# Session scoring written out step by step, with three score stages in place of two

## The edit

The loop over steps 2 to 7 becomes ten steps written out, with every index and semaphore value a constant; SyncE's loop over the stores is written out as well. A third stage is laid over `turn_in` and `square`, which are no longer in use at that point. A stage is used by every third group of 5 blocks. SyncE now starts store m and only then waits for store m - 1 to land, so two stores may be under way. Two semaphore increments that nothing reads are gone.

```diff
+STAGES = 3
...
-        stage = view(2 * OG * OBW, [2, OG * OBW], F32, at=L * D)
...
+        turn_at = top[0]
         turn_in = view(2 * SG * P, [2, SG, P], F32)
         square = view(2 * RB * D, [2, RB, D], F32)
...
+        stage = [view(OG * OBW, [OG * OBW], F32, at=a) for a in (L * D, L * D + OG * OBW, turn_at)]
...
-            step(0, 0, False, None)
-            step(1, 1, True, None)
-            with eng.Fori(0, (ST - 2) // 2) as i:
-                step(2 * i + 2, 0, True, (i, 0))
-                step(2 * i + 3, 1, True, (i, 1))
-            step(ST, 0, True, (ST // 2 - 1, 0))
-            step(ST + 1, 1, False, (ST // 2 - 1, 1))
+            for t in range(ST + 2):
+                step(t, t % 2, 1 <= t <= ST, (t // 2 - 1, t % 2) if t >= 2 else None)
...
-            dst = stage[:, m % 2, (j % OG) * OBW:(j % OG) * OBW + w]
+            dst = stage[(2 * OG * i + m) % STAGES][:, (j % OG) * OBW:(j % OG) * OBW + w]
...
-            sp.sem_inc(s_free, 2)
-
-            def store_scores(c):
-                i, par = c
-                for q in range(OB // OG):
-                    m = OG * par + q
-                    j = q * OG + OG - 1
-                    n = OB * par + j
-
-                    sp.wait_ge(s_scev[0], OB * i + n // 2 + 2)
-                    sp.sem_inc(s_staged, 1)
-                    sp.wait_ge(s_scev[1], OB * i + (n + 1) // 2 + 1)
-                    sp.sem_inc(s_staged, 1)
+            sp.sem_inc(s_free, STAGES)
+
+            def landed(m):
+
+                sp.wait_ge(s_out[m % STAGES], 16 * (m // STAGES + 1))
+                sp.sem_inc(s_free, 1)
+
+            pieces = OB // OG
+            for t in range(ST):
+                for q in range(pieces):
+                    m = t * pieces + q
+                    n = OB * (t % 2) + q * OG + OG - 1
+
+                    sp.wait_ge(s_scev[0], OB * (t // 2) + n // 2 + 2)
+                    sp.wait_ge(s_scev[1], OB * (t // 2) + (n + 1) // 2 + 1)
                     w = min(OG * OBW, N - q * OG * OBW)
-                    sp.dma_start(out[bass.ds((2 * i + par) * P, P), q * OG * OBW:q * OG * OBW + w],
-                                 stage[:, m % 2, 0:w]).then_inc(s_out[m % 2], 16)
-                    sp.wait_ge(s_out[m % 2], 16 * (OG * i + m // 2 + 1))
-                    sp.sem_inc(s_free, 1)
-            with sp.Fori(0, ST // 2) as i:
-                store_scores((i, 0))
-                store_scores((i, 1))
+                    sp.dma_start(out[t * P:t * P + P, q * OG * OBW:q * OG * OBW + w],
+                                 stage[m % STAGES][:, 0:w]).then_inc(s_out[m % STAGES], 16)
+                    if m:
+                        landed(m - 1)
+            landed(ST * pieces - 1)
```

More of the change, by code:

```diff
@@ L178, in build @@
         beta = view(L, [L], F32)
+        stage = [view(OG * OBW, [OG * OBW], F32, at=a) for a in (L * D, L * D + OG * OBW, turn_at)]
+        assert turn_at + OG * OBW <= top[0] - (2 * SG * D + 2 * D + 4 * P + L)
         assert max(top[0], layers) <= WORDS
@@ L255, in build @@
         s_emb = sem("embeddings_in")
-        s_out = [sem(f"out_stored{n}") for n in range(2)]
+        s_out = [sem(f"out_stored{n}") for n in range(STAGES)]
         s_w, s_w2 = sem("weights_in"), sem("weights2_in")
@@ L302, in build @@
         s_free = sem("stage_free")
-        s_staged = sem("stage_full")
         h1 = nc.dram_tensor("h1_rows", [NBLK * P, D], F32, kind="Internal").ap()
```

## The program it belongs to

```python
for _ in range(LAYERS):
    h = jax.ops.segment_sum(adj_val[:, None] * h[adj_col], adj_row, num_segments=N)
    acc = acc + h
graph_item_embs = acc / (LAYERS + 1)
combined = graph_item_embs[items] + item_features[items]
seq_hidden = jnp.take_along_axis(combined, alias_inputs[..., None], axis=1)
...
nh = jnp.tanh(jnp.concatenate([pos_b, seq_hidden], axis=-1) @ w_1)
nh = jax.nn.sigmoid(nh @ glu1_w.T + glu1_b + (hs @ glu2_w.T)[:, None, :])
beta = nh @ w_2 * mask
sess_emb = jnp.sum(beta * seq_hidden, axis=1)
select = W_K * _l2norm(sess_emb)
scores = select @ _l2norm(graph_item_embs).T      # 1024 x 12501
```

## The kernel as it stood

| | |
|---|---|
| median of 3 runs | 4508.85 us (4504.44 to 4516.64) |
| the profiled execution | 4549.31 us, its span 4547.6 us |
| mean granted clock of TensorE over the span | 0.866 of full speed |
| busy over the span | PE 70%, VectorE (DVE) 75%, ScalarE (ACT) 34%, GpSimd (POOL) 63% |
| score stores | 32 of 1,280 KB, median 9.4 us from issue to landing; 8 of 1,130.5 KB, median 20.1 us |
| gathers of session rows | 400, median 12.0 us to landing |

### Its profile

How to read it: one execution, slowest core, us unless ns; L and a number is a source line. 1 busy time by engine, 2 the same in 40 slices (tenths; PEclk the granted TensorE clock), 3 DMA queues, 4 the chain that set the end, 5 groups by cost and what they waited for, 6 DMA issues and landing times.

```text
span 4547.6 us, 84478 instructions
## 1 busy us (share of the span) xinstructions
PE 3202.9 (70%) x20531; PEld 2744.1 (60%) x20532; DVE 3392.0 (75%) x10502; ACT 1531.2 (34%) x4534; POOL 2882.5 (63%) x2829
## 2 busy tenths in 40 slices
PE   4959957994998599665455655656666564669798
PEld 3849956884887499655455555555556553335454
DVE  7979987998898799765766876867758656446565
ACT  3949915970894299000000000000000004435453
POOL 2465774678277647777377767677777763766640
PEclk9979988997999799987777987978878877788889
DMA  0011120111012111242332212122222213898973
GB/s 9 0 28 36 49 55 15 40 49 44 19 49 51 30 27 49 61 106 53 95 92 53 52 48 52 46 52 53 53 52 53 52 48 78 51 100 129 114 122 146
DMA packets 150465, 263.01 MB, mean 58 GB/s; under 512 B 48559, under 2 KB 101086, under 8 KB 145086
## 3 DMA queue, kind: packets, MB, share of 16 engines
q0 software_dynamic: 88000, 180.40, 23.0%
q1 hardware_dynamic: 62206, 79.56, 4.9%
HBM read 195.73 MB, written 64.05 MB: 57 GB/s over the span
## 4 chain that ended last, share of the span: by engine, by line
DVE 27%; PE 23%; issue 20%; POOL 17%; DMA 7%; DVEq 6%; ACT 0%; SPq 0%; ACTq 0%; POOLq 0%
POOL arena L519 14%; PE ps_app L1058 11%; DVE arena L726 9%; DMA scores<-arena 5%; DVE arena L694 5%; POOL arena L535 3%; PE ps_val L1021 3%; DVE arena L586 3%; DVE arena L651 2%; PE ps_rank L996 2%; PE ps_idx L1018 2%; DVEq L694 2%; PE ps_app L1100 2%; DVE arena L656 2%; DVEq L700 2%
## 5 line engine op out<-in xcount | busy, mean ns | idle before, releaser
L1058 PE MATMUL ps_app<-arena 128*128 x11520 | 1725.7, 312 | 878.0 <-DVE arena L694 272.4
L1058 PEld LDWEIGHTS ps_app<-arena 128*128 128x128 f32 x11520 | 1603.0, 222 | 994.0 <-issue 991.9
L519 POOL DMA_INDIRECT arena<-in_emb,arena x1175 | 1286.2, 1095 | 636.5 <-issue 347.9
L726 DVE TENSOR_TENSOR arena<-arena,ps_app 128x256 f32 x2880 | 1196.7, 416 | 585.1 <-PE ps_app L1058 556.4
L519 POOL DMA_INDIRECT arena<-h_rows,arena x1175 | 1120.1, 953 | 450.4 <-issue 346.4
L694 DVE TENSOR_SCALAR arena<-iota_r,arena 128x256 f32<-128x256 f32 x2880 | 1205.8, 420 | 116.1 <-issue 104.4
L1201 ACT ACTIVATE arena<-arena 125x128 bf16<-125x128 bf16 x3360 | 1072.3, 569 | 109.5 <-DVE arena L649 108.9
L1225 ACT ACTIVATE arena<-arena 128x128 f32 x70 | 20.6, 296 | 1960.2 <-ACTq L1218 1958.9
L1021 PE MATMUL ps_val<-arena 125*128 125x288 bf16 x3600 | 642.2, 287 | 0.0
L535 POOL DMA_INDIRECT arena<-combined_rows,idx x400 | 389.6, 974 | 271.4 <-issue 117.4
L1018 PE MATMUL ps_idx<-arena 125*128 125x288 bf16 x2400 | 496.7, 288 | 27.5 <-ACT arena L1201 26.4
(11 more groups left out here) (181 smaller groups left out, 2298.8 us busy)
## 6 DMA issues: line engine op xcount, KB each, us to landing
scores<-arena SPq DMA_DIRECT2D x32, 1280.0 KB, 9.4
arena<-in_emb,arena POOLq DMA_INDIRECT x1175
arena<-h_rows,arena POOLq DMA_INDIRECT x1175
scores<-arena SPq DMA_DIRECT2D x8, 1130.5 KB, 20.1
arena<-combined_rows,idx POOLq DMA_INDIRECT x400, 12.0
h_rows<-arena SPq DMA_DIRECT2D x1, 6272.0 KB, 23.6
combined_rows<-arena SPq DMA_DIRECT2D x7, 896.0 KB, 8.6
arena<-in_emb SPq DMA_DIRECT2D x6, 896.0 KB
```

Source lines behind the costliest of these rows:

```text
L519: pool.indirect_dma_start(out=gath[:, at:at + D], out_offset=None, in_=table[:, :], in_offset=bass.IndirectOffsetOnAxis(ap=idx_s[:, TG0[k] ...
L726: ins = dve.tensor_tensor(part, part, ps_app[n][:, u, :], ALU.add)
L1058: ins = pe.matmul(ps_app[b][:, u, r * P:r * P + P], hot[:, b, u, r * P:r * P + P], gath[:, bass.ds(offs[u], D)], start=True, stop=True)
```

## Measured

Run time stayed within half a per cent, down by 0.27%.

| | us |
|---|---|
| kernel before, beside the changed one | 4514.27 (4502.06 to 4525.11, 18 runs) |
| changed kernel | 4500.81 (4492.79 to 4518.54, 18 runs) |
| ratio | 0.9973, 95% interval 0.9966 to 0.9981 |

The change is worth 13 us, between 9 and 15 us by the interval, and not 70. The profiled execution of the kernel before (4549.31 us) lies well above its median, that of the changed kernel (4506.33 us) near its own; so the two profiles are compared by the make-up of the session stage and not by their spans or by the whole length of a stage.

The account below looks back on a forecast made before the run. It took TensorE, at 66 us a step, as the bound: about 100 us of removable waits were cut to about 74 us, then to 70 us after slower gathers and shorter issue, giving 4440 us, between 4400 and 4475 us.

Parts of the forecast that it names:

- The turn of the loop: Between loop rounds: two stretches of issue on the chain of waits, 12.0 and 15.2 us; all 27 us to go.
- Constants in place of registers: In the written-out steps: constants shorten issue a little; no size given.
- The third stage: VectorE's 74.7 us and ScalarE's 27.0 us of waits for a stage's release: most of the 75 us to go.
- The floor: In the six steps: TensorE's 132 us a round, 66 us a step, not 78, limits the saving to about 74 us.
- a small deduction: DMA engines busy 0.88 and 0.93 of the first two rounds: two stores at once give part back through slower gathers.
- The start: The last 550 us or so: three loop rounds of 155, 156 and 159 us, 470 us, about 78 us a step.
- The other side: DMA engines the true limit, second store delays gathers and TensorE: steps about 80 us, kernel about 4520 us; slower 0.04.

Follow-up runs that it names:

- the short stores: Changed kernel, ids still clamped, storing only the first 512 of the 2560 columns of each stage: 4455.89 us, ratio 0.9858 to the kernel before.

## Review

### Why the prediction was wrong

The main cause of the outcome: while session rows are gathered the DMA engines set the pace, because 73% of the gathered places read one and the same row of the table. The change takes away waits, but not the work of those engines, so it gained 13 us (ratio 0.9973) of the forecast 70. With the ids spread over the table, and nothing else changed, the kernel before the change fell from 4546.79 to 4429.04 us, and the changed kernel came to 4426.84 us: with the cause removed the change gains nothing that can be told from zero. Before the first store is issued, 65 gathers alone took 89.5% of the DMA engines' time over 82 us; with spread ids 64 gathers took 20.6% over 80 us.

**The turn of the loop: 27 us forecast, all of it to go.** The two gaps of 12 and 15 us between rounds of the loop did go. But with the steps written out and only two stages, the waits of VectorE and ScalarE for a free stage did not fall: they were 166.9 us in one profiled execution and 111.7 us in another, against 101.7 us in the kernel before. In the first of these the engines came sooner to stores that landed no sooner (9.7 us in the median, against 9.4). The kernel as a whole gained 0.21% on one chip (interval 0.12 to 0.30%) and 0.05% on another (interval from 0.14% faster to 0.04% slower). The step that failed is to take a gap that lies on the chain of waits as time saved; the chain's next members were stores, and they held. Constants in place of registers, which were to shorten issue a little, did not show: GpSimd's issue time between two gathers is 0.30 us in both profiles.

**The third stage: most of VectorE's 75 us forecast to go.** VectorE's wait fell from 74.7 to 46.3 us, but ScalarE's rose from 27.0 to 45.3 us, and the waits of TensorE's matmuls for gathered rows from 4 to 24 us. The step that failed is to take a third stage as the end of this wait: what was short was the DMA engines' time, not places to write. The median store took 22.8 us in place of 9.4, 30 to 40 us on the chain. Two stores under way shared the rate of one: the middle pair of steps moved 120 GB/s, against 123 before. The changed kernel and the one with two stages and written-out steps differed by 4.8 us on one chip, with overlapping runs; so what the third stage is worth alone was not settled.

**The floor: 66 us a step, from TensorE's 132 busy us in a round.** This missed twice. The 132 us were no floor: they were read at a mean granted clock of 0.89, and with spread ids the steps took 64 us each, with TensorE busy 121 of 126 us at 0.99. And the real floor with clamped ids was the DMA engines, whose share of 0.93 stood in the trace of the kernel before and was entered as a small deduction; 0.93 of that round's 156 us are 145 us of their time for two steps, more than TensorE's 132. The six steps took 465 us in one profiled execution of the changed kernel and 470 us in another, 77 to 78 us a step, and not 66. The start was off as well: the six steps of the kernel before took 489 us and not 470, as the first of the three windows added up began 20 us into its round.

**The other side.** The prediction named the mechanism, DMA engines that are the true limit and gathers delayed by a second store, as the way in which the kernel might become slower. The mechanism was right: gathers landed after 14.8 us in the median in place of 12.0, and TensorE waited for them. That it would cost more than the change saves was wrong: in the profile the middle pair of steps grew from 156 to 166 us, 83 us a step, but the others shrank, and the kernel ended 13 us sooner in the timed runs.

What could have been read in the profile of the kernel before: the loop's middle round moved 123 GB/s at a DMA share of 0.93. These are the windows in which the gathers are nearly alone (the first store is issued at 3982.8 us) and in which they are over (last three columns: granted clock, DMA share, GB/s):

```profile
3900.00:3990.00 90.00, 72.46 (x282) 42.22 (x282) 52.30 (x174) 45.92 (x113) 68.66 (x71) 0.84 0.90 59
...
4460.00:4548.00 88.00, 73.59 (x227) 34.52 (x226) 42.97 (x108) 28.31 (x43) 0.00 (x0) 0.91 0.35 146
```

Gathers with hardly a store beside them keep the engines busy 0.90 of the time for 59 GB/s, and stores without gathers 0.35 of the time for 146 GB/s. It is the gathers that fill the engines, and a wait for such engines can't be bought off with buffers. Why the gathers are so slow these rows don't tell; the runs with spread ids do.

### What to carry to other kernels

A wait for a buffer is worth a further buffer only where the transfer behind it could run faster; compare GB/s with the DMA share in a stretch with the transfers in question and in one without, before counting the wait as a gain. Here, at a share of 0.93, a second store under way only lengthened the first: 22.8 us in the median in place of 9.4. And look at the indices of a gather: the clamp that sends 73% of them to one row cost 118 us of 4547 here. Size a gain of this kind by timed runs: two profiled executions of one kernel, on two chips, differed by 33 us in the six steps in question.

### What the runs showed of the hardware that was not expected

Gathers that read mostly one row hold the DMA engines far longer than gathers of the same size from spread rows: 156 against 58 us for about 100 gathers and 10 stores. The gathers' packets alone took 126 against 25 us, and the stores' packets 30 against 33 us. What in the chip makes it so (a part of the memory, a channel, the order of the replies), and whether the place of the row matters, was not tried.

The turn of a hardware loop isn't a fixed price. VectorE stood 28.6 us in issue before its first work on the rows of a step with clamped ids, 15.5 us at the longest, and 4.2 us with spread ids, 3.4 us at the longest, in the same code. That its instructions are fetched through the same busy engines would explain it, but is not shown. The Trainium skill, "Runtime: NRT & Kernel Launch", section "Instruction fetch mechanics", says that a taken branch whose target lies outside the two pages held by an engine forces a DMA fetch before execution can go on. The trace agrees in so far as the gap grew from 3.4 to 15.5 us at the longest with the load on the DMA engines (busy 0.45 and 0.93 of the time in the middle steps).

TensorE's mean granted clock was 0.99 of full speed (2.4 GHz; the lower level is 1.2 GHz) in a window in which it was busy 121 of 126 us, and 0.89 in one where it was busy 134 of 166 us. It does not follow the busy share alone: with the short stores it was 0.91 in a window with 119 of 126 us busy. The 507 and 512 matmuls of the first two windows took 121 and 134 busy us, fewer at the higher clock, so busy time read from a stage at a lower clock is no floor.
